# A Perceiver layer on eight cores: state-space taps summed by TensorE, statistics of x on TensorE, a reordered top-32 attention

## What was changed

The products and sums of the taps leave VectorE, GpSimd and ScalarE. Instead the 4 base terms and the 7 stride powers are transposed by TensorE (PT, ZT) and multiplied in 8 groups of 16 features; a mask (own_column) keeps each feature's own column, and four matmuls with own_stride collect the taps, a fifth adds D_skip. The variance of x comes from squares of the centred x through TensorE instead of bn_stats; the load of `token` moves behind the weights, the one of `small` to ScalarE's queue. The angles of the powers are computed wholly by VectorE, ahead of the query's head mask. The exponentials overwrite the scores in PSUM. After the last round each batch is struck, inverted and multiplied before the other. The MLP's bias is an operand of Gelu, with one bank and one Gelu for each of four chunks.

```diff
-POWERS = list(range(1, BASE + 1)) + [BASE * a for a in EARLY] + [BASE * a for a in range(2, STRIDES) if a not in EARLY]
+POWERS = list(range(1, BASE + 1)) + [BASE * a for a in range(2, STRIDES)]
 NP_ = len(POWERS)
-LOW, MIDDLE, HIGH = slice(0, BASE), slice(BASE, BASE + len(EARLY)), slice(BASE + len(EARLY), NP_)
...
+LOW, HIGH = slice(0, BASE), slice(BASE, NP_)
+GROUP = P // STRIDES
+GROUPS = D // GROUP
...
+    taps = np.zeros((P, 2 * P))
+    for tap in range(T):
+        a, b = divmod(tap, BASE)
+        taps[b * T + a] = np.concatenate([np.tile(real[tap], P // NF), np.tile(imag[tap], P // NF)])
+    stride = np.repeat(np.arange(STRIDES), GROUP)
...
+        "own_column": np.tile(np.eye(GROUP), (STRIDES, 1)),
+        "own_stride": stride[:, None] == np.arange(T),
...
-        terms = sb("terms", [P, T, 2 * NS])
-        K = sb("K", [P, T])
-        KT = sb("KT", [T, P])
-        XF = sb("XF", [P, D])
+        ZT = sb("ZT", [P, GROUPS, STRIDES, GROUP])
+        PT = sb("PT", [P, BASE, D])
+        taps_own = sb("taps_own", [P, BASE, GROUPS, GROUP])
+        KT = sb("KT", [P, D])
...
-            load(small[:], "small", "in_small")
             sp.dma_start(ctxT[0:DV, 0], ap["ctxT"][:, 0]).then_inc(s["in_ctx0"], 16)
             sp.dma_start(ctxT[0:DV, 1], ap["ctxT"][:, 1]).then_inc(s["in_ctx1"], 16)
-            load(token[:], "token", "in_token")
-            load(wvf[DV:DV + 1, :], "bfilm", "in_bfilm")
+            load(const[:], "const", "in_const")
             load(tmask_u8[:], "tmask", "in_tmask")
             load(wpack[:], "wpack", "in_w")
-            load(const[:], "const", "in_const")
             load(row0[:], "row0", "in_row0")
+            load(wvf[DV:DV + 1, :], "bfilm", "in_bfilm")
...
-            v.tensor_scalar(ctxT[DV:DV + 1, 0], mask_u8[DV:DV + 1, 0], MASKED, -MASKED, ALU.mult, ALU.add).then_inc(s["mask_ready"], 1)
+            v.tensor_scalar(ctxT[DV:DV + 1], mask_u8[DV:DV + 1], MASKED, -MASKED, ALU.mult, ALU.add).then_inc(s["mask_ready"], 1)
+            dve.wait_ge(s["s4_dt"], 1)
+            step(v.tensor_scalar(turns[:], s4[:, 1, :], dt_[:], 1 / (2 * math.pi), ALU.mult, ALU.mult))
+            step(v.tensor_scalar(whole[:], turns[:], ROUNDER, -ROUNDER, ALU.add, ALU.add))
+            turned_by = mark(v.tensor_tensor(frac[:], turns[:], whole[:], ALU.subtract))
+
+            def multiples(part):
+                n = part.stop - part.start
+                powers = small[:, SMALL["powers"]][:, part].unsqueeze(2).broadcast_to([P, n, NS])
+                return mark(v.tensor_tensor(kfr[:, part, :], frac[:].unsqueeze(1).broadcast_to([P, n, NS]), powers, ALU.mult))
+
+            def rounded(part):
+                return mark(v.tensor_scalar(kround[:, part, :], kfr[:, part, :], ROUNDER, -ROUNDER, ALU.add, ALU.add))
+
+            def angles(part):
+                return mark(v.tensor_tensor(kang[:, part, :], kfr[:, part, :], kround[:, part, :], ALU.subtract))
+
+            def magnitude(part):
+                return v.scalar_tensor_tensor(kabs[:, part, :], kang[:, part, :], -1.0, kang[:, part, :], ALU.mult, ALU.max).then_inc(s["s4_kang"], 1)
+
+            need(turned_by)
+            low = multiples(LOW)
+            high = multiples(HIGH)
+            need(low)
+            low = rounded(LOW)
+            need(high)
+            high = rounded(HIGH)
+            need(low)
+            low = angles(LOW)
+            need(low)
+            magnitude(LOW)
+
 
             dve.wait_ge(s["q_ready"], 1)
             dve.wait_ge(s["in_first"], 16)
             q = ps_q[:, D:D + TOK].rearrange("p (b t) -> p b t", b=BC).unsqueeze(2).broadcast_to([P, BC, H, T])
             m = headmask.unsqueeze(1).unsqueeze(3).broadcast_to([P, BC, H, T])
             v.tensor_tensor(qbd[:], q, m, ALU.mult).then_inc(s["qbd_ready"], 1)
-
-            dve.wait_ge(s["s4_dt"], 1)
-            step(v.tensor_scalar(turns[:], s4[:, 1, :], dt_[:], 1 / (2 * math.pi), ALU.mult, ALU.mult))
-            done = mark(v.tensor_scalar(whole[:], turns[:], ROUNDER, -ROUNDER, ALU.add, ALU.add))
-            need(done)
-            v.tensor_tensor(frac[:], turns[:], whole[:], ALU.subtract).then_inc(s["s4_turn"], 1)
+            need(high)
+            high = angles(HIGH)
             dve.wait_ge(s["qk_ready"], 1)
             v.tensor_copy(qk[0:DV].rearrange("p b r -> p (b r)"), ps_q[0:DV, 256:512]).then_inc(s["qk_sb"], 1)
-
-            low, high = slice(0, BASE), slice(BASE, NP_)
-            powers = small[:, SMALL["powers"]][:, low].unsqueeze(2).broadcast_to([P, BASE, NS])
-            dve.wait_ge(s["s4_turn"], 1)
...
+            def inverted(b):
+                dve.wait_ge(s["den_ready"], b + 1)
+                v.reciprocal(rden[:, b:b + 1], den[:, b:b + 1]).then_inc(s["rden_ready"], 1)
 
             def probabilities(b):
                 dve.wait_ge(s["exp_ready"], b + 1)
                 dve.wait_ge(s["search_step"], struck_at(b, ROUNDS - 1))
-                v.scalar_tensor_tensor(prob[:, b, :], R[:, b, :], TAKEN, expS[:, b, :], ALU.is_equal, ALU.mult).then_inc(s["prob_ready"], 1)
-
-            strike(0, ROUNDS - 1, R[:, 0, :])
-            dve.wait_ge(s["den_ready"], BC)
-            inverted = mark(v.reciprocal(rden[:], den[:]))
-            strike(1, ROUNDS - 1, R[:, 1, :])
-            dve.wait_ge(s["tmask_ready"], 1)
-            need(inverted)
-            v.tensor_tensor(share[:], rden[:], tmask[:], ALU.mult).then_inc(s["share_ready"], 1)
+                v.scalar_tensor_tensor(prob[:, b, :], R[:, b, :], TAKEN, ps_score[b][:, :], ALU.is_equal, ALU.mult).then_inc(s["prob_ready"], 1)
+
             for b in range(BC):
...
+            for r in range(1, ROUNDS - 1):
+                for b in range(BC):
+                    largest(b, r, R[:, b, :])
+                for b in range(BC):
+                    strike(b, r, R[:, b, :])
+            for b in range(BC):
+                largest(b, ROUNDS - 1, R[:, b, :])
+            for b in range(BC):
+                strike(b, ROUNDS - 1, R[:, b, :])
+                inverted(b)
                 probabilities(b)
...
+
+            dve.wait_ge(s["s4_sums"], 1)
+            dve.wait_ge(s["in_const"], 16)
+            columns = own_column.unsqueeze(1).unsqueeze(1).broadcast_to([P, BASE, GROUPS, GROUP])
+            v.tensor_tensor(taps_own[:], ps_sums[:, :].rearrange("p (g b d) -> p b g d", g=GROUPS, b=BASE), columns, ALU.mult).then_inc(s["s4_own"], 1)
+            dve.wait_ge(s["rs_in_ready"], 1)
+            dve.wait_ge(s["xg_ready"], 1)
+            dve.wait_ge(s["in_rows"], 16)
+            v.scalar_tensor_tensor(xnb[:], ps_w[0:TOK, 0:D], rs_in[0:TOK, 3:4], row("b_in"), ALU.mult, ALU.add).then_inc(s["xnb_ready"], 1)
+            dve.wait_ge(s["in_w"], 16)
+            v.tensor_reduce(w2sum[:], w2, AX_X, ALU.add).then_inc(s["w2sum_ready"], 1)
+            dve.wait_ge(s["w2sum_ready"], 1)
+            v.tensor_scalar(w2mean[:], w2sum[:], 1.0 / D, None, ALU.mult).then_inc(s["w2mean_ready"], 1)
...
+            dve.wait_ge(s["s4_KF_sb"], 1)
+            dve.wait_ge(s["spec_ready"], 1)
+            v.tensor_tensor(spec[:], KF[:], ps_w[:, 0:D].unsqueeze(1).broadcast_to([P, 2, D]), ALU.mult).then_inc(s["specprod_ready"], 1)
...
+            pe.wait_ge(s["ones_set"], 1)
+            pe.wait_ge(s["sqx_ready"], 1)
+            for b in range(BC):
+                mm(ps_y[:, b:b + 1], sqx[:, b].rearrange("p h t -> p (h t)"), mean_col[:], start=True, stop=True)
+            mm(ps_y[:, BC:BC + 1], sqt[:].rearrange("p i t -> p (i t)"), mean_col[:], start=True, stop=True).then_inc(s["var_ready"], 1)
...
-                for c in range(HC // 2):
-                    k = half * HC // 2 + c
-                    mm(hidden(k), w1[:, k * P:(k + 1) * P], col("b_ffn").broadcast_to([P, TOK]), start=(c == 0), stop=False)
-                    mm(hidden(k), first_row("b1")[:, k * P:(k + 1) * P], ones[:, 0:TOK], start=False, stop=False)
-
             keep_warm(WARM["scores"])
-            for i in range(1, 4):
+            pulse("search_step", 1, PULSE)
+            pe.wait_ge(s["var_in_ready"], 1)
+            mm(ps_y[0:TOK, D:2 * D], xT, center, start=True, stop=True).then_inc(s["xc_ready"], 1)
+            for i in range(2, 7):
                 pulse("search_step", i, PULSE)
...
+            pe.wait_ge(s["in_row0"], 16)
+            for k in range(HC):
+                mm(ps_w[:, k:k + 1], w1[:, k * P:(k + 1) * P], col("b_ffn"), start=(k == 0), stop=False)
+                last = mm(ps_w[:, k:k + 1], first_row("b1")[:, k * P:(k + 1) * P], ones[:, 0:1], start=False, stop=(k == HC - 1))
+            last.then_inc(s["b1_ready"], 1)
...
+            pe.wait_ge(s["in_const"], 16)
+            pe.wait_ge(s["s4_P"], 1)
+            for b in range(BASE):
+                last = tr(ps_PT[:, b * D:(b + 1) * D], Pb[:, b].rearrange("p c n -> p (c n)"), ident)
+            last.then_inc(s["s4_PT"], 1)
+            pulse("search_step", 10, PULSE, ps_y)
+            pe.wait_ge(s["wvf_sb"], 2)
```

(195 more changed lines are left out.)

240 lines of the change are left out of this document (68 added, 172 removed).

## What the kernel has to compute

```python
Q = (x_text @ Wq).reshape(Bb, Tt, H, DH)
K = (x_vision @ Wk).reshape(Bb, Gg, H, DH)
scores = jnp.einsum('bthd,bghd->bhtg', Q, K) / np.sqrt(DH)
topv, topi = jax.lax.top_k(scores, K_TOP)              # 32 of 512
probs = jax.nn.softmax(topv, axis=-1)
attn_mean = zeros.at[..., topi].set(probs).mean(axis=1)
c_t = attn_mean @ (x_vision @ Wv)
x = layernorm(x_text, g_norm_in, b_norm_in)
scale_in, shift_in = split(c_t @ W_film_in + b_film_in)
x = x * (1.0 + mod_gate * scale_in) + mod_gate * shift_in
# s4d: taps K[d, l] = 2 Re sum_n dC[d, n] exp(dtA[d, n] * l), l = 0..31,
# y = causal convolution of x with K (by FFT) + x * D_skip
y = s4d(x, log_dt, A_re, A_im, C_re, C_im, D_skip)
y = y * (1.0 + mod_gate * scale_out) + mod_gate * shift_out
xt = x_text + y
# then xt += gelu(layernorm(xt) @ W1 + b1) @ W2 + b2, layernorm, self attention, experts
```

## Baseline

| what | before |
| --- | --- |
| times, us | median 68.5 of 3 (67.85 to 70.66) |
| profiled execution: span of the slowest core, us | 65.7 |
| spans of the 8 cores, us | 64.4 to 65.7 |
| busy TensorE / VectorE / ScalarE / GpSimd, us | 59.8 / 43.5 / 35.8 / 26.3 |
| granted TensorE clock, mean of a die | 0.985 and 0.997 |
| chain that ended last | TensorE 75%, DMA 10%, VectorE 6% |

### One profiled run, no edit

How to read it: one execution, slowest core, us unless ns; L and a number is a source line. 1 busy time by engine, 2 the same in 40 slices (tenths; PEclk the granted TensorE clock), 3 DMA queues, 4 the chain that set the end, 5 groups by cost and what they waited for, 6 DMA issues and landing times.

```text
span 65.7 us, 1518 instructions; the slowest of 8 cores (64.4 to 65.7 us)
## 1 busy us (share of the span) xinstructions
PE 59.8 (91%) x537; PEld 42.8 (65%) x537; DVE 43.5 (66%) x179; ACT 35.8 (55%) x120; POOL 26.3 (40%) x39
## 2 busy tenths in 40 slices
PE   5999796599999999999999999999999999999920
PEld 5988535398759899957677877774333645786510
DVE  4226509999999999994468671557489397934020
ACT  5358944899977998665801910224443555641200
POOL 1007906899999999100850045001100012333030
PEclk9999999999999999999999999999999999999985
DMA  0789989999999999999930000000000000000000
GB/s 0 140 138 212 204 311 329 308 333 312 354 324 339 329 339 329 314 349 339 389 120 10 0 10 0 0 0 0 0 0 0 0 0 10 5 0 0 0 0 20
DMA packets 1981, 9.64 MB, mean 147 GB/s; under 512 B 371, under 2 KB 948, under 8 KB 1462
## 3 DMA queue, kind: packets, MB, share of 16 engines
q1 hardware_dynamic: 1974, 9.55, 46.8%
HBM read 9.51 MB, written 0.03 MB: 145 GB/s over the span
## 4 chain that ended last, share of the span: by engine, by line
PE 75%; DMA 10%; DVE 6%; SPq 4%; issue 1%; ACT 0%; DVEq 0%
PE ps_film L725 12%; DMA token<-in_token 10%; PE ps_y L725 7%; PE ps_score L919 6%; PE ps_score L807 3%; PE ps_w L936 3%; PE ps_y L936 3%; PE ps L725 3%; PE ps L919 3%; PE ps_film L919 3%; SPq L392 2%; PE ps_score L945 2%; PE ps_score L944 2%; PE ps_q L816 2%; PE ps_att L927 2%; PE ps_q L927 2%
## 5 line engine op out<-in xcount | busy, mean ns | idle before, releaser
L725 PE MATMUL ps_film<-const-bfloat16-1.0 128*128 128x128 bf16 x179 | 16.2, 239 | 2.2 <-DVE top L495 1.2
L725 PEld LDWEIGHTS ps_film<-const-bfloat16-1.0 128*128 128x128 bf16 x179 | 12.5, 110 | 5.2 <-issue 1.8
L991 ACT ACT_TABLE_LOAD x5 | 6.4, 1283 | 0.8 <-PEq L1314 0.7
L1162 POOL TENSOR_TENSOR rsz<-msz,halfneg 128x1 f32<-128x1 f32 x4 | 2.2, 561 | 11.5 <-ACT junk L1129 11.5
L725 PE MATMUL ps_y<-const-bfloat16-1.0 128*128 128x128 bf16 x74 | 5.5, 221 | 0.0
L725 PEld LDWEIGHTS ps_y<-const-bfloat16-1.0 128*128 128x128 bf16 x74 | 4.7, 102 | 1.2 <-issue 1.2
L919 PE MATMUL ps_score<-wg,hT 128*64 128x512 f32 x16 | 4.3, 618 | 0.1
L656 DVE SCALAR_TENSOR_TENSOR sg<-th,ps_score 128x512 f32<-128x512 f32 x4 | 2.8, 688 | 2.4 <-ACT th L1119 2.4
L1119 ACT ACTIVATE th<-ps_score,rhalf 128x512 f32<-128x512 f32 x4 | 2.7, 682 | 2.4 <-PE ps_score L919 1.4
L499 DVE MATCH_REPLACE8 R<-top,R 128x512 f32<-128x512 f32 x6 | 4.0, 670 | 0.0
L1222 POOL TENSOR_TENSOR terms<-Z,Pb 128x512 f32<-128x512 f32 (+1 forms) x4 | 3.9, 994 | 0.2
(11 more groups left out here) (277 smaller groups left out, 141.7 us busy)
## 6 DMA issues: line engine op xcount, KB each, us to landing
wg<-in_wg SPq DMA_DIRECT2D x1, 2048.0 KB, 15.1
wu<-in_wu SPq DMA_DIRECT2D x1, 2048.0 KB, 21.1
wd<-in_wd SPq DMA_DIRECT2D x1, 2048.0 KB, 25.8
wpack<-in_wpack SPq DMA_DIRECT2D x1, 1140.0 KB, 8.8
rows<-in_rows SPq DMA_DIRECT2D x1, 516.0 KB, 10.9
ctxT<-in_ctxT SPq DMA_DIRECT2D x2, 192.0 KB, 5.6
ctxG<-in_ctxG SPq DMA_DIRECT2D x1, 384.0 KB, 9.1
token<-in_token SPq DMA_DIRECT2D x1, 192.0 KB, 6.3
```

What stands on the lines that cost most here:

```text
L725: mm(idle[:, 0:P], unit, unit, start=True, stop=True)
L991: a(nothing[:, n:n + 1], ones[:, 0:1], func)
L1162: g.tensor_tensor(dst, src, halfneg[0:dst.shape[0], 0:dst.shape[1]], ALU.pow).then_inc(s[done], 1)
```

## On the chip

Slower: a run takes 25.8% more time than it did.

The change makes the kernel slower: 85.56 us (85.39 to 85.81, 5 runs) against 68.50, a ratio of 1.258 with a 95% interval of 1.247 to 1.270. The profiled execution spans 83.6 us on its slowest core, 17.9 more than before.

What follows compares the result with a forecast made beforehand. VectorE was taken to bound the kernel where the change acts. An earlier FiLM matmul (1.0 us), the taps' spectrum off the path (1.0) and MLP overlap (0.2 at most) sum to 2.2 us won: 66.3 us, range 64.6 to 68.2.

Steps and rivals of the forecast that it cites:

- What follows stays: Behind the terms summed to 2.2 us: the rest of the kernel was taken to keep its time, no gain or loss.
- The search starts at 10.3 us: VectorE: the wait for x goes, phases ahead of the queries delay the scores; search starts near 10.3 us, winning 0.3.
- the phases would delay the queries: VectorE ahead of the scores: the phases stand before the queries and take about 3 us, so the scores come later.
- VectorE's savings: VectorE after the search starts: scaling of maxima 1.15 us, rounding and small steps 0.6, batch 0 ended early 0.7, product 0.5.
- Powers of Z near 18 us, tap sums until 21.0, attention right behind: GpSimd's last powers near 18 us, TensorE's tap sums until 21.0, then both batches' attention and context, 3.6 us.
- The five matmuls that collect the taps, priced at 1.8 us: TensorE, ahead of batch 1's context: five added matmuls for the taps cost 1.8 us before the FiLM matmul.
- The taps' spectrum leaves the path, 1.0 us: Between the FiLM product and the spectral product: the spectrum is ready early and no longer on the path, 1.0 us won.
- The overlap of the MLP's chunks (0.2 at most): In the MLP: its four chunks overlap better, winning 0.2 us at most.
- The strongest way to a slower kernel: Powers late, copies queued behind ScalarE's exponentials, attention at 23.5, tap matmuls adding 1.2 us net: 69.7 us; chance of slower 0.10.

Runs made afterwards that it cites:

- the other two repairs: Changed kernel with 32 more warming matmuls ahead of the queries, plus 30 in the attention stretch and bias sums 64 columns wide instead of one: 76.30 us, ratio 1.133.

## Afterwards

### Why the prediction was wrong

The forecast was 66.3 us, 2.2 us faster; measured were 85.56, 17.1 slower. It counted instructions at the durations that they had in the kernel before and took the remainder, from the convolution on, as unchanged.

**What follows stays: wrong, and this is the main cause.** From the product behind the convolution to the last product the kernel took 30.98 us before and 39.80 on the slowest core after, with half the granted clock from 35 to 60 us. Two runs show the cause from both sides. With 30 warming matmuls put back between attention, taps and convolution, the changed kernel took 76.45 us instead of 85.56. With only the warming thinned there (20 matmuls fewer), and nothing else of the change, the kernel before took 78.26 us instead of 68.86. So 9.1 of the 17.1 us are the long fall of TensorE's clock, and the thinner warming among small matmuls is enough to bring it about. The change leaves 18 of 36 warming matmuls between the first attention matmul and the convolution's product; the forecast read them as filler in waits, and gave them no worth. No idle gap was needed: in the thinned kernel TensorE was busy all the way into the fall, with 24 matmuls of 32 columns in a row. The Trainium skill (TensorE: Matmul & The Clock Gate, Part 1) says that the clock gate follows how busy the array has recently been. Read beside the removed keep_warm lines, that rule points at this loss, though not at its size, and the profile's busy share does not show it: TensorE was busy for 25.00 of the 25 us from 35 to 60 at half clock.

**The search starts at 10.3 us: wrong by 1.5 to 2.6 us.** It started between 11.8 and 12.9 us, against 9.3 to 10.6 before. That the phases would delay the queries was seen, and they did, by 2.6 us (head mask at 7.99, not 5.43). What was missed is that TensorE then ran the query and score matmuls at half pace (3.42 us for the four score matmuls on the slowest core, against 2.03 before). With the queries put ahead of the phases, on top of the added warming, the time went from 76.45 to 74.38 us; even then five cores of eight started the search at 11.6 to 12.2 us, behind warming matmuls at half pace.

**VectorE's savings: right.** The product from PSUM took 0.69 us, as forecast, the scaling of the maxima left the engine and batch 0 was ended first. None of it reached the end, as VectorE then waited 4.49 us ahead of the first reciprocal.

**Powers of Z near 18 us, tap sums until 21.0, attention right behind: the powers nearly, the rest wrong by 8 to 9 us.** GpSimd ended the powers at 19.0 us, against 25.3 for its last ones before. The sums ran from 27.36 to 29.3. Between stand 2.4 us of bias sums, 1.2 of transposes, the FiLM weights' product at half clock (1.96) and pulses of warming matmuls that no longer wait but still cost (54 matmuls up to the attention, 4.0 us); the small exponentials on ScalarE stand in the same chain, behind the copies. The forecast priced the sums by when their input is ready, and not by the queue of the engine that runs them. With the added warming and the queries early the kernel took 74.38 us against 68.02, 6.4 more. On a core whose clock was up and whose search began at 9.89 us, the last product came 3.4 us later than on that core before: 0.3 at the search, 1.8 from there to the attention, 1.2 from the attention to the convolution, where 48 warming matmuls now stand instead of 36, and 0.1 behind it. On the slowest core it came another 4.5 us later, with a search that began at 12.13 us and four us of half clock behind it. That the 1.8 us are the queue is read from the timelines and not shown: no run took the tap sums out, thinned the 54 warming matmuls, or put the small exponentials ahead of the copies. Moving the bias sums earlier did not shorten it (75.09 us). The five matmuls that collect the taps, priced at 1.8 us, took 0.7.

**The taps' spectrum leaves the path, 1.0 us: right in kind, 0.6 in size.** On core 7, whose clock was up there, the FiLM product to the spectral product took 1.30 us (35.91 to 37.21) against 2.18 before; the way on to the convolution's product took 1.56 against 1.28. The overlap of the MLP's chunks (0.2 at most) gave 0.1 at best: 30.84 us from the convolution to the last product, on a core whose clock was back by then, against 30.98.

The strongest way to a slower kernel was named as late powers and queued copies, 69.7 us. The copies did queue, for want of transposes; the powers were not late, and the clock was not in it.

### What to carry to other kernels

Where a kernel keeps TensorE warm by hand, the warming belongs to the cost of every edit nearby: count what is removed and what small matmuls are added, and look at the granted clock of all cores before anything else. TensorE's busy share can be 100% at half speed, and a fall can last long: here 20 matmuls on a constant fewer brought 30 us at half clock on one core of eight, and the slowest core is the time. Work moved to an engine that "only waits" is to be placed in that engine's order, instruction by instruction, with its filler that no longer fills a wait.

### What the runs showed of the hardware

The granted clock in the rows is not the whole pace. In the changed kernel with 36 warming matmuls ahead of the queries instead of 4 (and the other two repairs), these 36 in a row took 4.00 us on core 6 and 2.28 on core 7, and both cores' stretches read 1.00:

```profile
7.62 4.00 PE L725 MATMUL ps_film<-const-bfloat16-1.0 128*128 128x128 bf16 x36
```

```profile
6.29 2.28 PE L725 MATMUL ps_film<-const-bfloat16-1.0 128*128 128x128 bf16 x36
```

```profile
core 6: us, PE busy (x) PEld busy (x) DVE busy (x) ACT busy (x) POOL busy (x), PEclk, DMA share, GB/s
7.00:12.00 5.00, 5.00 (x42) 4.86 (x43) 2.12 (x7) 1.23 (x6) 2.26 (x2) 1.00 0.96 317
```

That is 0.111 us a matmul against 0.063. All cores start so (23 in 2.61 us, in every trace), and core 6 only left that pace near 13 us: its next 13 took 1.25 us, not 0.93. The changed kernel shows the same on cores 2, 4 and 6, the three without an early fall in the record: what looked like a clock that had held was one that had not yet risen. The Trainium skill (TensorE: Matmul & The Clock Gate, Part 1) gives about 107 ns for such a matmul at 1.2 GHz and 56 at 2.4. The 111 and 63 ns here are close to these, the last matmul's own end included. Until the first recorded change, the warming matmuls' own duration is the better reading.

How long a half clock lasts varied by core for one program, from none (core 7 of the changed kernel, after 30 us) to about 30 us; what sets it was not tried.
